# Two early tile lists instead of one, and the last chunk's routing moved between the first expert tiles

## The diff under test

There are now two early lists: 3 tiles named from the counts after 5 chunks, and 4 more from the counts after 7 chunks, so 7 early tiles and 16 others; the number of tiles stays 23. The first list is computed inside the chunk loop, in step 6. The last chunk's scoring, ranking and placing (`score`, `rank`, `choose`, `place_pairs`, `keep_rows`) leave the chunk loop: they are issued after the turning of the first tile, around that tile's first products; the second list is computed there too. On SP the loads of rows for the first three tiles are issued ahead of the weight loads and wait for five chunks' scatters, the filler for unused rows comes first, and the other filler stores come after the weights of tiles 0 and 1.

```diff
@@ -31,8 +31,15 @@
 FILL_UNIT = EXP * ROOM
-SEEN = 6
-EARLY = -(-(TOPK * SEEN * TILE - EXP * (TILE - 1)) // TILE)
+def full_tiles(n):
+    return -(-(TOPK * n * TILE - EXP * (TILE - 1)) // TILE)
+SEEN = (5, 7)
+FIRST, EARLY = full_tiles(SEEN[0]), full_tiles(SEEN[1])
 WIDE, NARROW = 16 - EARLY, 7
 REST = WIDE + NARROW
 TILES = EARLY + REST
@@ -197,6 +204,8 @@
         early_past = sb("early_past", [P, EARLY, EXP])
         early_skip = sb("early_skip", [P, EARLY, EXP])
         early_at = sb("early_at", [P, EARLY])
+        next_unit = sb("next_unit", [P, EXP])
+        taken_all = sb("taken_all", [P, EXP])
         whole_at = sb("whole_at", [P, MAXU // 2])
         rest_unit = sb("rest_unit", [P, EXP])
         rest_units = sb("rest_units", [P, EXP])
@@ -342,36 +351,41 @@
                              ffn[:, bass.ds(e, 1), which, :, :].rearrange("p e h n -> p (e h n)").bitcast(F32))\
                   .then_inc(sems[i % NW], 16)
+            sp.wait_ge(s_filler, 2)
+            sp.dma_start(slots[FILL_UNIT * UNIT:(FILL_UNIT + 2) * UNIT, :].rearrange("(p r) w -> p (r w)", p=P),
+                         filler[:, :, :].rearrange("p r w -> p (r w)")).then_inc(s_fillout, 16)
             sp.wait_ge(s_early, 1)
+            for c in range(SEEN[0]):
+                sp.wait_ge(s_spread[c], 16 * RPT * TOPK)
+            for i in range(FIRST):
+                load_picked(sp, i)
             sp.wait_ge(s_ffn_lo, EXP)
             for i in range(NW - 1):
                 load_weights(i, 0, w1, s_w1)
                 load_weights(i, 1, w2, s_w2)
             load_weights(NW - 1, 0, w1, s_w1)
-            for c in range(SEEN):
-                sp.wait_ge(s_spread[c], 16 * RPT * TOPK)
-            for i in range(NPICK):
-                load_picked(sp, i)
-            sp.wait_ge(s_filler, 2)
-            sp.dma_start(slots[FILL_UNIT * UNIT:(FILL_UNIT + 2) * UNIT, :].rearrange("(p r) w -> p (r w)", p=P),
-                         filler[:, :, :].rearrange("p r w -> p (r w)")).then_inc(s_fillout, 16)
-            write_fillers(sp, range(EXP))
             def next_picked(i):
-                if i + NPICK < TILES:
-                    if i + NPICK == EARLY:
-                        sp.wait_ge(s_where, 1)
+                q = i + NPICK
+                if q < TILES:
+                    if q == FIRST:
+                        for c in range(SEEN[0], SEEN[1]):
+                            sp.wait_ge(s_spread[c], 16 * RPT * TOPK)
+                    if q == EARLY:
                         sp.wait_ge(s_fillout, 16 * (EXP + 1))
-                        for c in range(SEEN, CHUNKS):
+                        for c in range(SEEN[1], CHUNKS):
                             sp.wait_ge(s_spread[c], 16 * RPT * TOPK)
                     sp.wait_ge(c_tin, i + 1)
                     sp.wait_ge(c_words, i + 1)
-                    load_picked(sp, i + NPICK)
+                    load_picked(sp, q)
             for i in range(TILES):
-                if i + NPICK != EARLY:
+                waits = i + NPICK in (FIRST, EARLY)
+                if not waits:
                     next_picked(i)
                 if i + NW < TILES:
+                    if i + NW == FIRST:
+                        sp.wait_ge(s_early, 2)
                     if i + NW == EARLY:
                         sp.wait_ge(s_where, 1)
                     sp.wait_ge(c_up, 2 * i + 2)
@@ -379,7 +393,9 @@
                 if i + NW - 1 < TILES:
                     wait(sp, c_down, i)
                     load_weights(i + NW - 1, 1, w2, s_w2)
-                if i + NPICK == EARLY:
+                if i < 2:
+                    write_fillers(sp, range(i * EXP // 2, (i + 1) * EXP // 2))
+                if waits:
                     next_picked(i)
                 if i >= EARLY and i - EARLY < XPARTS:
                     k = i - EARLY
@@ -528,25 +544,23 @@
             evict_main(0)
             split_x(2)
             evict_part(0)
-            for s in range(1, CHUNKS + 1):
-                if s < CHUNKS:
-                    gelu_a(s, 1)
-                    high_a(s, 1)
+            for s in range(1, CHUNKS):
+                gelu_a(s, 1)
+                high_a(s, 1)
                 keep_rows(s - 1)
                 if s + 2 < CHUNKS:
                     split_x(s + 2)
                 if s + 1 < CHUNKS:
                     high_cexp(s + 1)
-                if s < CHUNKS:
-                    high_ffn(s - 1)
+                high_ffn(s - 1)
                 if s + 1 == CHUNKS:
                     high_ffn(s)
                 if s + 1 < CHUNKS:
                     gelu_a(s + 1, 0)
                     high_a(s + 1, 0)
-                if s < CHUNKS:
-                    evict_main(s)
-                    evict_part(s)
+                evict_main(s)
+                evict_part(s)
             def gelu_c(i, g):
                 act.wait_ge(c_up, 2 * i + g + 1)
                 act.activation(by_block(i, hp[:, g, :]), by_block(i, hp[:, g, :]), ACT.Gelu).then_inc(c_gelu, 1)
@@ -564,6 +578,7 @@
                 act.activation(xs[:, i % 2, 0, 0:width], dx[:, 0:width], ACT.Copy).then_inc(c_xhi, 1)
             split_picked(0)
+            keep_rows(CHUNKS - 1)
             for i in range(TILES):
                 gelu_c(i, 0)
                 if i + 1 < TILES:
@@ -649,31 +664,47 @@
                                        AX, ALU.add))
                 dve.tensor_copy(slot[:, c, :], slot_f[:, :]).then_inc(s_slot, 1)
-            def list_early():
+            def count_seen():
+                link(dve.tensor_tensor(seen[:, :], run[:, :, 0], room[:, :], ALU.subtract))
+            def count_whole(k):
                 link(dve.tensor_tensor(whole[:, :, :], seen[:, :].unsqueeze(2).to_broadcast((P, EXP, MAXU // 2)),
                                        whole_at[:, :].unsqueeze(1).to_broadcast((P, EXP, MAXU // 2)), ALU.is_ge))
                 link(dve.tensor_reduce(wholes[:, :], whole[:, :, :], AX, ALU.add))
+                if k == 1:
+                    link(dve.tensor_tensor(wholes[:, :], wholes[:, :], taken_all[:, :], ALU.subtract))
                 link(dve.tensor_tensor_scan(wholes_upto[:, :], ones_f[:, 0:EXP], wholes[:, :], 0.0,
                                             ALU.mult, ALU.add))
-                dve.tensor_tensor(early_past[:, :, :],
-                                  entry[:, 0:EARLY].unsqueeze(2).to_broadcast((P, EARLY, EXP)),
-                                  wholes_upto[:, :].unsqueeze(1).to_broadcast((P, EARLY, EXP)), ALU.is_ge)
+            def list_early(k):
+                n = FIRST if k == 0 else EARLY - FIRST
+                at = REST + (0 if k == 0 else FIRST)
+                unit = first_unit if k == 0 else next_unit
+                dve.tensor_tensor(early_past[:, 0:n, :], entry[:, 0:n].unsqueeze(2).to_broadcast((P, n, EXP)),
+                                  wholes_upto[:, :].unsqueeze(1).to_broadcast((P, n, EXP)), ALU.is_ge)
                 link(dve.tensor_tensor(wholes_left[:, :], wholes[:, :], wholes_upto[:, :], ALU.subtract))
-                dve.scalar_tensor_tensor(taken_max[:, :], wholes_left[:, :], float(EARLY), wholes[:, :],
+                dve.scalar_tensor_tensor(taken_max[:, :], wholes_left[:, :], float(n), wholes[:, :],
                                          ALU.add, ALU.min)
-                link(dve.scalar_tensor_tensor(early_off[:, 0:EXP], wholes_left[:, :], 2.0, first_unit[:, :],
+                link(dve.scalar_tensor_tensor(early_off[:, 0:EXP], wholes_left[:, :], 2.0, unit[:, :],
                                               ALU.mult, ALU.add))
                 dve.tensor_scalar(taken[:, :], taken_max[:, :], 0.0, None, ALU.max)
                 link(dve.tensor_tensor(early_jump[:, :], early_off[:, 1:EXP + 1], early_off[:, 0:EXP], ALU.subtract))
-                dve.tensor_reduce(owner_f[:, REST:TILES], early_past[:, :, :], AX, ALU.add)
-                link(dve.tensor_tensor(early_skip[:, :, :], early_past[:, :, :],
-                                       early_jump[:, :].unsqueeze(1).to_broadcast((P, EARLY, EXP)), ALU.mult))
-                dve.tensor_scalar(owner_i[:, REST:TILES], owner_f[:, REST:TILES], float(EXP - 1), None, ALU.min)
-                link(dve.tensor_reduce(early_at[:, :], early_skip[:, :, :], AX, ALU.add))
-                link(dve.tensor_tensor(early_at[:, :], early_at[:, :], entry2[:, 0:EARLY], ALU.add))
-                dve.tensor_scalar(where_i[:, REST:TILES], early_at[:, :], float(FILL_UNIT), float(UNIT),
+                dve.tensor_reduce(owner_f[:, at:at + n], early_past[:, 0:n, :], AX, ALU.add)
+                link(dve.tensor_tensor(early_skip[:, 0:n, :], early_past[:, 0:n, :],
+                                       early_jump[:, :].unsqueeze(1).to_broadcast((P, n, EXP)), ALU.mult))
+                dve.tensor_scalar(owner_i[:, at:at + n], owner_f[:, at:at + n], float(EXP - 1), None, ALU.min)
+                link(dve.tensor_reduce(early_at[:, 0:n], early_skip[:, 0:n, :], AX, ALU.add))
```

(72 more changed lines are left out.)

## What the kernel has to compute

```python
h = gelu(x @ fc1_w.T + fc1_b)
shared = h @ fc2_w.T + fc2_b                     # 96 features
expert_x = h @ experts_w[indices].T + experts_b  # 32 features, 16 experts, one per sequence
y = concatenate([shared, expert_x], -1)
scores = y @ router_w.T
top_v, top_i = top_k(scores, 2)
routing_w = softmax(top_v)
for e in range(8):
    w_e = sum(where(top_i == e, routing_w, 0), -1)
    out = out + gelu(y @ expert_w1[e].T) @ expert_w2[e].T * w_e
return x + out
```

## The kernel as it stood

| | |
|---|---|
| median of 3 runs | 270.73 us (270.49 to 271.01) |
| the profiled execution's own time | 271.25 us |
| its span in the profile | 269.5 us |
| PE busy | 216.7 us, 80% of the span |
| DVE busy | 182.7 us, 68% |
| ACT busy | 160.6 us, 60% |
| POOL busy | 145.5 us, 54% |
| chain that ended last | PE 64%, DVE 14%, DMA 8%, SP's sequencer 4% |

### One profiled run, no edit

The page is one execution under the profiler, slowest core; times in us unless marked ns, Lnnn a source line. Parts: engine busy times, 40 slices in busy tenths (PEclk is TensorE's granted clock), DMA queues, the critical chain, the costliest instruction groups (busy, mean ns, idle before and its releaser), DMA issues.

```text
span 269.5 us, 4337 instructions
## 1 busy us (share of the span) xinstructions
PE 216.7 (80%) x1088; PEld 172.5 (64%) x1088; DVE 182.7 (68%) x503; ACT 160.6 (60%) x231; POOL 145.5 (54%) x162
## 2 busy tenths in 40 slices
PE   6998999999994318899599999999999999960000
PEld 1676777787772216787378888888888887850000
DVE  3568789889879403889457777777777777750383
ACT  4898898989883103766437767656856857620000
POOL 4002767777778777315455665577547447376000
PEclk9999999999998555999989999999999999995555
DMA  5377437462111799861967899987796885210897
GB/s 157 88 238 252 134 95 229 137 212 87 57 46 50 296 300 333 294 235 48 310 238 244 313 310 325 322 294 252 271 319 235 293 287 197 90 58 10 291 361 285
DMA packets 27371, 57.89 MB, mean 215 GB/s; under 512 B 5288, under 2 KB 10416, under 8 KB 27346
## 3 DMA queue, kind: packets, MB, share of 16 engines
q1 hardware_dynamic: 22050, 48.61, 52.2%
q0 software_dynamic: 4544, 8.54, 10.0%
q10 hardware_dynamic: 752, 0.47, 0.6%
HBM read 20.42 MB, written 13.97 MB: 128 GB/s over the span
## 4 chain that ended last, share of the span: by engine, by line
PE 64%; DVE 14%; DMA 8%; SPq 4%; issue 4%; ACT 3%; POOL 1%; POOLq 0%; DVEq 0%; ACTq 0%
PE dn L985 17%; PE hp L972 16%; PE hp L860 8%; PE dx L883 7%; PE dn L870 7%; DVE hs L807 4%; DMA ffn<-results 3%; PE dx L949 3%; PE sc L958 3%; DMA picked<-slots 3%; PE sc L897 2%; DMA picked<-in_fc1T 2%; SPq L340 1%; SPq L341 1%; DVE yT L829 1%
## 5 line engine op out<-in xcount | busy, mean ns | idle before, releaser
L439 POOL DMA_INDIRECT results<-y_rows,back x78 | 76.7, 983 | 60.8 <-DVE y_rows L819 41.7
L431 POOL DMA_INDIRECT slots<-y_rows,slot x64 | 66.0, 1031 | 41.2 <-issue 40.0
L972 PE MATMUL hp<-xs,w 128*128 128x512 f32 (+1 forms) x276 | 65.1, 372 | 4.2 <-DVE hs L807 2.5
L552 ACT ACTIVATE hp<-hp 128x1024 f32<-128x1024 f32 (+1 forms) x46 | 40.5, 879 | 46.0 <-PE hp L972 44.8
L985 PE MATMUL dn<-hs,w 128*128 128x512 f32 (+1 forms) x276 | 65.4, 373 | 0.0
L972 PEld LDWEIGHTS hp<-xs,w 128*128 128x128 f32 x276 | 48.4, 194 | 15.7 <-issue 4.8
L807 DVE TENSOR_TENSOR hs<-hp,hs 128x1024 fp32r<-128x1024 f32 (+1 forms) x46 | 48.7, 1058 | 7.0 <-ACT hs L557 6.8
L985 PEld LDWEIGHTS dn<-hs,w 128*128 128x128 f32 x276 | 46.5, 192 | 7.5
L557 ACT ACTIVATE hs<-hp 128x1024 fp32r<-128x1024 f32 (+1 forms) x46 | 41.3, 898 | 0.8
L829 DVE COPY yT<-dn 128x512 f32<-128x512 f32 (+1 forms) x23 | 14.0, 610 | 18.5 <-PE dn L985 18.5
L870 PE MATMUL dn<-hs,fc 128*96 128x512 f32 x96 | 25.6, 401 | 0.3 <-DVE hs L592 0.3
(11 more groups left out here) (136 smaller groups left out, 217.4 us busy)
## 6 DMA issues: line engine op xcount, KB each, us to landing
w<-ffn SPq DMA_DIRECT2D x46, 512.0 KB, 3.6
picked<-slots SPq DMA_DIRECT2D x16, 264.0 KB, 3.3
ffn<-results SPq DMA_DIRECT2D x8, 512.0 KB, 7.5
slots<-filler SPq DMA_DIRECT2D x9, 264.0 KB, 3.2
x_raw<-in_xT SPq DMA_DIRECT2D x8, 256.0 KB
cexp_raw<-in_cexpT SPq DMA_DIRECT2D x32, 64.0 KB
x_rows<-in_w1T SPq DMA_DIRECT2D x4, 512.0 KB, 4.1
x_rows<-in_w2T SPq DMA_DIRECT2D x4, 512.0 KB, 5.2
```

The costliest lines, as they stand in the source:

```text
L431: pool.indirect_dma_start(out=slots, out_offset=bass.IndirectOffsetOnAxis(ap=slot[:, c, n:n + 1], axis=0), in_=y_rows[:, c, n // TOPK, :], ...
L439: pool.indirect_dma_start(out=results, out_offset=bass.IndirectOffsetOnAxis(ap=back[:, i, r:r + 1], axis=0), in_=rows[:, i % NROWS, r, :], ...
L552: act.activation(by_block(i, hp[:, g, :]), by_block(i, hp[:, g, :]), ACT.Gelu).then_inc(c_gelu, 1)
L972: mm = pe.matmul(hp[:, g, n * TILE:n * TILE + width], w1[:, i % NW, w, cols], xs[:, i % 2, v, 0:width], start=m == 0, stop=m == 2)
```

## Timing with the edit

Faster: a run takes 4.9% less time than it did.

| | before | changed |
|---|---|---|
| median | 270.67 us | 257.18 us (256.66 to 260.65, 10 runs) |
| ratio to before | | 0.951, 95% interval 0.947 to 0.955 |
| span of the profiled execution | 269.5 us | 255.6 us |
| PE busy | 216.7 us, 80% | 213.8 us, 84% |
| DVE busy | 182.7 us, 68% | 185.2 us, 72% |

A forecast was written before the change was run, and what follows sets the result against it. The prediction took PE to be idle before the first expert tile, waiting last for the row loads. Its terms, -12 + 2 - 2.65 + 1, made about -11.5 us, for 259.5 us, range 256 to 264.5.

The forecast's parts named there:

- Tile 0 would start 12 us earlier: At the first expert tile: rows and first weights there by about 89 us, its product starting near 90 us, 12 us earlier.
- lengthen the loop by 2 us: Step 6 of the chunk loop: the 2.6 us first list meets 0.77 us of DVE idle, ending the loop about 2 us later.
- Counted back by 24 steps of 1.27 us from 109.74 us: POOL's scatters: counted back from its last scatter's start, the fifth chunk's last was put near 78 us.
- The last chunk's ranking between the tiles would give 2 us back: Choosing, second list and placing, some 6.5 us of DVE, stand ahead of tile 0's and 1's splits; about 2 us lost.
- Tile 3's rows would come late, for about 1 us: Tile 3's rows need seven chunks' scatters, done near 102.5 us, and come near 106 us: up to 2 us lost, summed as 1.
- The stall of 2.65 us at tile 5 would go: At tile 5, whose rows hung on the late list, the stall of 2.65 us should go.
- Nothing moves in the tail: In the tail of the kernel nothing was to move; no term in the sum.
- Slower by stalls at tiles 1 to 3: DVE's added work and the seventh chunk's scatters stall tiles 1 to 3 over 12 us: about 273 us; slower 0.04.

## Review

### Why the prediction was right, and which of its terms were off

**The main cause.** The kernel became 13.5 us faster because the loads of the first three tiles' rows are issued at 81.19 us instead of 95.74 us, so that TensorE starts the first expert tile 3.86 us after the end of the chunk loop instead of 18.17 us. This takes both halves of the change to the loads. With the wait for a sixth chunk's scatters put back alone, the kernel took 266.72 us; with the five weight loads put back ahead of the rows alone, 267.50 us: either costs 9.5 to 10.3 of the 13.5 us. The swap of rows and weights alone, in the kernel before, made it 0.7% slower (0.3 to 1.1%). The list that names these tiles had to come earlier as well: in the kernel before it ended at 86.94 us, later than the rows now go out. This part was not put back alone, so its share is not shown.

SP's queue is why the order matters: it issues in program order, and a load that waits stops everything behind it. With the weights ahead, SP stood at their wait for DVE, issued them from 85.47 us on, and issued the rows at 93.51 us. The Trainium skill, page "DMA: Bandwidth & Descriptors", section "Anatomy of one DMA — SWDGE (gpsimd) path", says of DMA engines that a wait on a semaphore is made by the issuing sequencer before dispatch and not by them. The traces agree: with the weights ahead, rows that could have gone out at 81 us went out at 93.51 us.

**Tile 0 would start 12 us earlier: right, 13.03 us measured.** The first list, moved into the chunk loop, was to lengthen the loop by 2 us and cost 1.28; 0.68 us of it, the counting, stand one step earlier than the prediction put them. Rows and weights were there in time. Counted back by 24 steps of 1.27 us from 109.74 us, as the prediction did, the fifth chunk's last scatter comes out at 79.3 us and not 78; in the changed kernel it started at 77.92 us. Of what the prediction had the rows wait for in the kernel before, the six chunks' scatters were not a wait. SP's last wait there was for the list:

```profile
SPq L339 <- DVE where_i L675: 25.6, 1, 25.6
```

From the list's end to 95.74 us SP was busy issuing. The scatters of six chunks hold the rows only once these stand ahead of the weights: in the kernel before with that swap alone they went out at 92.42 us.

**The last chunk's ranking between the tiles would give 2 us back: right in kind, mis-sized.** The gain, by how much earlier TensorE starts a tile than in the kernel before, had gone from 13.03 us at tile 0's first product to 12.08 us at the turning of tile 2, so about 1 us came back. TensorE's clock set against it: in the kernel before, the granted clock (as a share of full speed) fell to 0.50, the lower level of 1.2 GHz, after TensorE's idle stretch from 83.79 us, and tile 0's first product took 2.93 us; in the changed kernel it was still at 1.00, the level of 2.4 GHz, and took 1.66. The Trainium skill, page "TensorE: Matmul & The Clock Gate", section "What's actually happening", says the throttled level is the default and activity releases it. The traces agree: in the kernel before, the clock stood at 0.50 until 106 us and at 0.93 from 106 to 110 us, after the first products. The prediction's sum had no term for this; it named the clock only on its way to a slower kernel. With the ranking put back ahead of tile 0 alone, the kernel took 260.96 us, so its place is worth about 3.8 us of the 13.5.

**Tile 3's rows would come late, for about 1 us: right in kind, mis-sized and laid to a part of the cause.** The gain fell by 3.30 us, from 12.08 to 8.78, at tile 3. The prediction put it down to the seventh chunk's scatters, done near 102.5 us. They do hold the rows, but only at first: with four filler stores moved behind that load, SP waited for these scatters and issued the load at 101.51 us. In the changed kernel the four stores stood ahead of it on SP's queue, issued from 99.41 to 103.31 us, and it went out at 104.30 us. The stores in turn had waited 1.0 us for the last chunk's counts, which the change moved between the tiles. When the changed kernel was run again beside the one with the stores behind, the load went out at 103.48 us and PE's wait was 1.12 us, against 101.51 and 0.42 us; the total did not move (256.52 and 256.31 us), as tile 5's rows then came late. Only 1.70 of the 3.30 us are the wait. In the same stretch, 98 to 102 us, TensorE's granted clock was 0.59, after a wait of 3.14 us for DVE's backlog of the last chunk's work: tile 2's turning took 1.05 us instead of 0.60, and six matmuls 2.73 us instead of 1.64, which makes 1.5 us more.

**The stall of 2.65 us at tile 5 would go: right, and worth more.** From tile 3 to tile 6 the gain rose by 4.47 us, from 8.78 to 13.25. Beside the wait itself, the kernel before ran six matmuls in 2.91 us instead of 1.56 right after it, another 1.3 us at the lower clock. The rest, about 0.5 us, was won between tiles 3 and 4, where PE in the kernel before waited for DVE and in the changed kernel did not. The two lines of the kernel before:

```profile
121.80 1.64 PE L972 MATMUL hp<-xs,w 128*128 128x512 f32 x6 [0.28 <-DVE hs L807]
...
134.05 2.91 PE L985 MATMUL dn<-hs,w 128*128 128x512 f32 x6
```

**Nothing moves in the tail: right.** The gain is 13.25 us at tile 6 and 13.29 us at the last tile.

The terms of the forecast add up to 11.65 us, which the prediction calls about 11.5, and 13.5 were measured. The errors are 1.0 us at the start, 1.0 us for the ranking and 1.8 us for tile 5 on the good side, 2.3 us for tile 3 on the other. That the total came so close is in part luck: more than half of what the first three were short by was taken back by the fourth. Slower by stalls at tiles 1 to 3, the strongest way to the other side, did not happen: from tile 0's first product to tile 3's turning 4.25 us of the gain went, not 12.

### What to carry to other kernels

On a queue that issues in order, sort the loads by when their own condition is met, not by when they were easy to write down: here the load that could go first stood behind five that could not, and with either its place or the smaller number of chunks that it waits for put back, two thirds of the gain or more were gone. After moving work on such a queue, look at what now stands behind it: the filler stores, of no use to any tile near by, made a wait at tile 3, and when they were moved back on the queue they made one at tile 5. Price an idle stretch of TensorE with what follows it too, the products that run at the lower clock until it rises.

### What the runs showed of the hardware

Putting loads earlier made the kernel slower where it pushed other work back: with rows ahead of the weights in the kernel before, tile 0's first product began 2.14 us earlier and the kernel took 0.7% longer, some 2 us. And a TensorE wait of some 3 us had two outcomes in nearly the same kernel. PE's timeline at tile 1, first the changed kernel's second profile, then that of the kernel with four filler stores moved behind tile 3's rows:

```profile
96.23 2.90 PE L1012 MATMUL hp<-xs,w 128*128 128x512 f32 x6 [2.82 <-DVE hs L839]
```
```profile
96.25 1.64 PE L1012 MATMUL hp<-xs,w 128*128 128x512 f32 x6 [2.82 <-DVE hs L839]
```

After the same wait of 2.82 us the product ran at the lower clock in one (granted 0.50 from 97 to 98 us) and at full clock in the other (1.00), so 1.3 us of such a difference belongs to neither kernel.
